# Dot products of ten edge groups: two additions each moved from VectorE to GpSimd

**Trace summary.** The page is one execution under the profiler, slowest core; times in us unless marked ns, Lnnn a source line. Parts: engine busy times, 40 slices in busy tenths (PEclk is TensorE's granted clock), DMA queues, the critical chain, the costliest instruction groups (busy, mean ns, idle before and its releaser), DMA issues.

```text
span 1451.7 us, 26791 instructions
## 1 busy us (share of the span) xinstructions
PE 1221.9 (84%) x7872; PEld 1070.8 (74%) x7872; DVE 1004.8 (69%) x2147; ACT 957.3 (66%) x2128; POOL 1016.1 (70%) x920
## 2 busy tenths in 40 slices
PE   2477678887499343999999999999999999999993
PEld 0244335555366143999999999999999999999993
DVE  7999997986499893755757655755755575556653
ACT  4788896885266363766767666766666776667662
POOL 7788688766477304777777766777776777778785
PEclk9977767999799676999999999999999999999997
DMA  9889976444666202423433422433422342233333
GB/s 331 236 266 284 287 203 145 72 70 49 163 218 216 93 10 84 106 47 48 103 48 55 105 44 47 104 52 49 107 47 44 48 109 48 47 45 55 51 55 41
DMA packets 131884, 153.54 MB, mean 106 GB/s; under 512 B 17164, under 2 KB 118604, under 8 KB 131680
## 3 DMA queue, kind: packets, MB, share of 16 engines
q0 software_dynamic: 51648, 64.60, 27.2%
q1 hardware_dynamic: 58512, 66.59, 14.2%
q10 hardware_dynamic: 21648, 21.49, 4.3%
HBM read 98.82 MB, written 53.81 MB: 105 GB/s over the span
## 4 chain that ended last, share of the span: by engine, by line
PE 52%; issue 4%; POOL 3%; ACT 2%; DMA 1%; DVE 0%; ACTq 0%; POOLq 0%; DVEq 0%
PE f_ps_y L1580 25%; PE f_ps_h L1568 24%; PE f_ps_x L1558 2%; POOL out L1459 1%; POOL xg L1441 1%; POOL sg L1445 1%; ACT h_all L1508 0%; ACT h_hi L1507 0%; DMA sg<-stat_rows,idx_row 0%; DMA sg<-stat_rows,idx_now 0%; ACT f_xn L1492 0%; ACT y_all L1518 0%; DMA out<-clean,put_now 0%; DVE h_lo L1618 0%; ACT w_hi L1335 0%
## 5 line engine op out<-in xcount | busy, mean ns | idle before, releaser
L1507 ACT ACTIVATE h_hi<-f_ps_h,c_b 128x384 fp32r<-128x384 f32 (+1 forms) x416 | 237.2, 570 | 262.9 <-PE f_ps_h L1568 262.9
L1618 DVE TENSOR_TENSOR h_lo<-h_all,h_hi 128x768 fp32r<-128x768 f32 (+1 forms) x208 | 184.1, 885 | 259.2 <-ACT h_all L1508 258.5
L1580 PE MATMUL f_ps_y<-w_hi,h_hi 128*128 128x256 f32 x1136 | 325.1, 286 | 0.7 <-DVE h_lo L1618 0.7
L1580 PE MATMUL f_ps_y<-w_lo,h_hi 128*128 128x256 f32 x1136 | 320.0, 282 | 0.0
L1580 PE MATMUL f_ps_y<-w_hi,h_lo 128*128 128x256 f32 x1136 | 319.9, 282 | 0.0
L1459 POOL DMA_INDIRECT out<-clean,put_now x159 | 263.0, 1654 | 56.8 <-issue 50.0
L1441 POOL DMA_INDIRECT xg<-out,idx_now x159 | 192.9, 1213 | 130.4 <-issue 120.0
L1568 PE MATMUL f_ps_h<-x_hi,w_hi 128*128 128x384 f32 (+1 forms) x832 | 271.8, 327 | 8.1 <-issue 3.5
L1568 PE MATMUL f_ps_h<-x_lo,w_hi 128*128 128x384 f32 (+1 forms) x832 | 269.4, 324 | 0.0
L1568 PE MATMUL f_ps_h<-x_hi,w_lo 128*128 128x384 f32 (+1 forms) x832 | 269.1, 323 | 0.0
L1508 ACT ACTIVATE h_all<-f_ps_h,c_b 128x384 f32<-128x384 f32 (+1 forms) x416 | 238.3, 573 | 0.0
(11 more groups left out here) (215 smaller groups left out, 2255.7 us busy)
## 6 DMA issues: line engine op xcount, KB each, us to landing
shared<-out SPq DMA_DIRECT2D x40, 512.0 KB, 3.4
w_raw<-in_w SPq DMA_DIRECT2D x16, 1024.0 KB, 7.4
xin<-in_x SPq DMA_DIRECT2D x24, 512.0 KB, 7.6
out<-xin ACTq DMA_DIRECT2D x24, 512.0 KB, 5.0
shared<-in_x SPq DMA_DIRECT2D x16, 512.0 KB, 5.5
out<-shared ACTq DMA_DIRECT2D x16, 512.0 KB, 5.5
dst_row<-in_dst SPq DMA_DIRECT2D x20, 256.0 KB, 4.6
xg<-out,idx_now POOLq DMA_INDIRECT x159
```

The costliest lines, as they stand in the source:

```text
L1507: nc.scalar.activation(h_hi[:, f, :n * P], ps_h[:, f % SLOTS, :n * P], ACT.Relu, bias=b1[:, e, f:f + 1])
L1580: ins = nc.tensor.matmul(ps_y[:, i], x[:, f, i * P:(i + 1) * P], weights[s][:, w], start=i != 1 and f == 0 and n == 0, stop=f == KF - 1 an ...
L1618: tt(h_lo[:, pair, :n * P], h_all[j % 2][:, :, :n * P], h_hi[:, pair, :n * P].bitcast(F32), ALU.subtract).then_inc(h_lo_ready, 1)
```

**Starting point.**

| what | value |
|---|---|
| median of 3 runs | 1450.41 us (1445.53 to 1452.19) |
| the profiled execution, its own time | 1453.49 us |
| its span in the trace | 1451.7 us |
| busy in the span: PE, DVE, ACT, POOL | 1221.9, 1004.8, 957.3, 1016.1 us |
| busy from 255 to 290 us (35 us): PE, DVE, ACT, POOL | 30.20, 34.67, 29.82, 27.93 us, granted clock 1.00 |
| busy from 290 to 325 us: PE, DVE, ACT, POOL | 30.64, 29.70, 28.55, 24.08 us, granted clock 0.95 |
| the two additions on DVE, L715 and L720 | 498 ns each (median), 20 of each |
| indirect writes L418 | 80, first at 127.0 us, last at 369.9 us |

**Reference program.**

```python
s = node_features[:, :MUL][sender]
v = node_features[:, MUL:].reshape(-1, MUL, 3)[sender]
dot = jnp.einsum('eui,ei->eu', v, sh1)
crs = jnp.cross(v, sh1[:, None, :])
m0 = (w[:, 0] * s + w[:, 3] * dot * inv_sqrt3) * inv_sqrt2
m1 = (w[:, 1, :, None] * s[:, :, None] * sh1[:, None, :] + w[:, 2, :, None] * v + w[:, 4, :, None] * crs * inv_sqrt2) * inv_sqrt3
agg0 = jax.ops.segment_sum(m0, receiver, num_segments=NN) / AVG_NEIGH
```

**Modification.** For groups 10 to 19 GpSimd performs the two additions, into one of two buffers `dot`, and raises `dot_ready`. It does so for group g+2 just before the write of group g. VectorE keeps its own additions for groups 0 to 9; for the others it waits for `dot_ready` ahead of the multiplication by `w(3)`. The buffer of zeros shares the memory of the second `dot` buffer.

```diff
+        dot = [tmp_f, sb("dot", [P, GT, MUL])]
-        zero = sb("zero", [P, D])
+        zero = dot[1][:].rearrange("p t c -> p (t c)")
...
+            def dots(g):
+                xv = y[g % 2][:, :, :, MUL:].rearrange("p t j (u i) -> p t j u i", i=3)
+                pool.wait_ge(y_ready, g + 1)
+                pool.wait_ge(msg_ready, max(g - 1, STEPS))
+                chain.link(nc.gpsimd.tensor_tensor(dot[g % 2][:], xv[:, :, 1, :, 0], xv[:, :, 2, :, 1], ALU.add))
+                nc.gpsimd.tensor_tensor(dot[g % 2][:], dot[g % 2][:], xv[:, :, 3, :, 2], ALU.add).then_inc(dot_ready, 1)
+                pool.wait_ge(dot_ready, g - STEPS + 1)
...
             for g in range(EG):
+                if STEPS <= g + 2 < EG:
+                    dots(g + 2)
                 scatter(g)
...
-                chain.mark(tt(tmp_d[:], xv[:, :, 1, :, 0], xv[:, :, 2, :, 1], ALU.add))
+                own_dot = g < STEPS
+                if own_dot:
+                    chain.mark(tt(tmp_d[:], xv[:, :, 1, :, 0], xv[:, :, 2, :, 1], ALU.add))
...
-                chain.wait(3)
-                chain.mark(tt(tmp_f[:], tmp_d[:], xv[:, :, 3, :, 2], ALU.add))
+                if own_dot:
+                    chain.wait(3)
+                    chain.mark(tt(tmp_f[:], tmp_d[:], xv[:, :, 3, :, 2], ALU.add))
...
-                chain.mark(tt(tmp_d[:], tmp_f[:], w(3), ALU.mult))
+                if not own_dot:
+                    v.wait_ge(dot_ready, g - STEPS + 1)
+                chain.mark(tt(tmp_d[:], tmp_f[:] if own_dot else dot[g % 2][:], w(3), ALU.mult))
```

More of the change, by code:

```diff
@@ L274, in edge_and_node_block @@
         w_taken = sem("w_taken")
+        dot_ready = sem("dot_ready")
         row_ready = sem("row_ready")
@@ L421, in scatter @@
                     ).then_inc(scattered[g % 2], 16)
+            def dots(g):
[5 more added lines that the diff above has]
+                pool.wait_ge(dot_ready, g - STEPS + 1)
             nc.gpsimd.memset(minus_half[:], -0.5)
-            nc.gpsimd.memset(zero[:], 0.0).then_inc(cleared, 1)
+            nc.gpsimd.memset(zero, 0.0).then_inc(cleared, 1)
             pool.wait_ge(edges_in, 32)
@@ L431, in _ @@
             for t in range(2 * GT):
-                pool.dma_start(trash_v[t], zero[:]).then_inc(scattered[t % 2], 16)
+                pool.dma_start(trash_v[t], zero).then_inc(scattered[t % 2], 16)
             node_scales(1)
```

**After the run.** New time over old: 1.012, so slower.

| | before | after |
|---|---|---|
| median, us | 1450.24 (1445.53 to 1452.19) | 1466.7 (1466.37 to 1467.99) |
| ratio, 95% interval | | 1.012 (1.0095 to 1.0145) |
| profiled execution, own time / span, us | 1453.49 / 1451.7 | 1467.99 / 1466.2 |
| last transform on TensorE starts, us | 359.42 | 368.74 |
| last indirect write starts, us | 369.95 | 385.91 |

The kernel is 1.2% slower. The edge stage ends 15.9 us later (the reload), and the span is 14.5 us longer, so the loss lies in this stage. What follows the reload takes 1078.0 us before and 1076.6 us after.

What follows compares the result with a forecast made beforehand. The prediction took the loop of TensorE and ScalarE, 11.53 us per group, to set the pace. VectorE's relief gained 0 and GpSimd's lag lost 2.6 us, giving 1453 us, range 1447 to 1460.

Steps and rivals of the forecast that it cites:

- no measurable change: Whole kernel: time within 0.5% of before, chance 0.74; slower by over 0.5% had 0.20, faster 0.06.
- What bounds the stage before the change: Edge stage: TensorE and ScalarE's loop sets the 11.53 us period; VectorE's shed 1.0 us per group gains nothing.
- The price of the additions: GpSimd, per group: each addition estimated at 0.9 to 1.2 us, a pair with its waits about 2.2 us.
- the additions fill that idle time and exceed it: GpSimd behind the root: additions cover the 1.1 to 1.2 us idle for a landing; cycle becomes about 11.5 us.
- 9.0 + 2.2 + 0.3 = 11.5 us: GpSimd's cycle: 9.0 us from first write to root's end, about 2.2 for the pair with waits; about 11.5 us.
- Behind the last root GpSimd recovers: GpSimd after group 15: without roots it makes up its lag of up to 1 us per group; TensorE's loss stays.
- Delays TensorE by some 2 to 3 us: Edge stage: GpSimd's late start and lag use up 3.1 us of slack, then cost TensorE 2 to 3 us in all.

**Why the prediction was wrong.**

It forecast 1453 us, within 1447 to 1460, and no measurable change as the likeliest case; the kernel took 1466.7 us.

**Main cause.** GpSimd's own program became longer than TensorE's period, and the write-out of the edge stage queues behind it. One GpSimd cycle (a group's four writes, the reciprocal roots, the sum and the idle time between them) was 10.1 us before the change and 13.3 us after, against TensorE's 11.53 us. In the six cycles from group 8 to group 14 GpSimd lost 14.2 us, with 1.9 us before them; the last write started 16.0 us later, and the span grew by 14.5. With the same two additions on GpSimd but their result unused, so that no engine waited for them, TensorE kept its old pace (last transform at 360.2 against 359.4 us) and the kernel still took 1476.6 us, with the last write at 395.4 us; 5.1 us of that lateness were there ahead of the first sum, 20.4 us arose behind it. With the additions cut to 128x4 elements and every wait kept, the last write started only 1.45 us later than before the change and the kernel took 1450.5 us (ratio 1.000, 0.9989 to 1.0012). Some 5 us of that were gained elsewhere, as the part behind the edge stage took 1072.9 us instead of 1078.0; the messages of this kernel lack most of the new sums, and its experts ran fewer matmuls.

**What bounds the stage before the change: right.** TensorE and ScalarE set the period, and VectorE's 1.0 us per group was slack. With VectorE's additions left out and nobody doing them, the last write started at 370.3 us against 370.0. The time was 0.4% lower, but outside this stage: the part behind it took 1074.3 us instead of 1078.0, with 1128 instead of 1136 matmuls in each of three products of the experts. These messages lack the new sums, which may change the routing; no run isolates that.

**The price of the additions: about right.** The forecast had 0.9 to 1.2 us each; they took 0.97 and 0.80 us in the groups with roots, 1.83 us for the pair with the gap between them. Behind the last root the first one was recorded with 1.55 us, 0.5 us of it beside the last write, so the pair added 2.0 us there. VectorE took 0.50 us for each. The Trainium skill, GPSIMD Engine Reference, section 3.1, puts a GpSimd add of two inputs, over 2048 elements, at roughly twice VectorE's time; the trace agrees in the groups with roots, with 1.6 to 1.9 times.

**The step that failed: "the additions fill that idle time and exceed it".** The forecast counted a GpSimd cycle of about 11.5 us, just inside TensorE's period. For that it took the 1.1 us of idle time before each write for a wait until the previous group's writes had landed, as the row's releaser said, which the additions would cover. It was not such a wait. Two of these gaps before the change:

```profile
272.12 1.56 POOL L418 DMA_INDIRECT out<-rows,upd_row  x1 [0.30 <-issue]
...
274.06 1.04 POOL L390 TENSOR_TENSOR edge_rstd<-edge_var,minus_half 128x4 f32<-128x4 f32 x1
276.20 1.62 POOL L418 DMA_INDIRECT out<-rows,upd_row  x1 [1.11 <-DMA out<-rows,upd_row]
...
282.92 1.53 POOL L418 DMA_INDIRECT out<-rows,upd_row  x1 [0.30 <-issue]
...
285.24 1.15 POOL L390 TENSOR_TENSOR edge_rstd<-edge_var,minus_half 128x4 f32<-128x4 f32 x1
287.45 1.61 POOL L418 DMA_INDIRECT out<-rows,upd_row  x1 [1.07 <-DMA out<-rows,upd_row]
```

The gaps behind the root are nearly constant (1.06 to 1.24 us in five groups), while the distance to the previous write's start varies from 4.08 to 4.53 us. They stand behind arithmetic: where a write follows a gather or another write, 0.30 us is idle, as at the first write of group 8 before the change. With the additions, which end in a wait, the gaps became 2.17 to 2.55 us. So the cycle was not 9.0 + 2.2 + 0.3 = 11.5 us but 9.2 + 1.8 + 2.3 = 13.3 us. With the last wait taken out the idle time was 1.1 to 1.5 us and the kernel took 1461.6 us; with the two register reads moved ahead of the additions it was 1.1 to 1.3 us and the kernel took 1462.1. Both give back about 8 us at the last write.

**"Behind the last root GpSimd recovers": wrong as well.** Without roots a cycle with a sum took 12.6 us once and then 11.5 to 11.9 us, so nothing was caught up. The 3.9 us of idle time that GpSimd showed in these groups before the change was used up by the sums, which added 2.0 us behind the last write, and their idle time of 2.2 us. With the sums of only the last four groups moved, the kernel took 1456.9 us (ratio 1.0025, 1.001 to 1.0039). With either the last wait out or the reads moved, these cycles took 10.7 to 11.1 us, and GpSimd did recover there.

**"Delays TensorE by some 2 to 3 us": 9.3 us.** The forecast had the first sum come 3.4 us after VectorE asked for it; VectorE waited 6.8 us: it asked at 238.3 us and not near 244, and the sum was there at 245.1. TensorE had to wait for VectorE four times for the weights, 0.15 to 1.40 us, and once, at the last group, 2.44 us for the messages. Two of the waits cost more than themselves: behind 1.40 and 1.22 us the period was 15.9 and 15.7 us instead of 11.5. There the granted clock fell to a mean of 0.67, between the levels of 1.2 and 2.4 GHz, and the aggregation took 7.2 us instead of 4.6. Behind the wait of 1.10 us the clock stayed at 1.00 and the period was 12.7 us. The Trainium skill, TensorE: Matmul & The Clock Gate, part 1, describes that the array's clock is gated down when TensorE has not been busy. The two falls agree: from 256 to 262 us, ahead of the first of them, TensorE was busy 4.11 of 6.00 us.

This loss is real but hidden behind GpSimd's. The last group's rows were ready at 372.3 us, and GpSimd, still at the writes of the group before, started on them at 380.3. The two losses overlap: with the 7.0 us that lay before the change between the rows' being ready (363.0) and the last write's start (370.0), an estimate for a GpSimd that kept up is a last write at 379.3 us, 9.3 us later than before instead of 16.0. No run shows TensorE's loss by itself.

**What to carry to other kernels.**

Before work is moved to an engine that "has idle time", add up one of its cycles with every gap in it and compare that with the period of the stage; a gap that stays the same when its supposed releaser moves is latency of that engine's own program, and new work in front does not fill it. A wait at the end of the moved work keeps the engine from running ahead: here it cost about 1.1 us of idle time per group beside 1.8 us of arithmetic. To tell occupancy from coupling, leave the work on the engine and let nobody read its result; then keep the waits and shrink the work. Here these two runs together decided the cause. And see whether a kernel that leaves part of the work out changes the data, and with it the work of a later stage.

**What the runs showed of the hardware.**

- **GpSimd's indirect writes were longer in the traces with a busier VectorE.** Between 245 and 345 us the 24 writes out of `rows` took 1640 to 1691 ns on average in the three traces with VectorE busy 81 to 83 us, and 1700 to 1957 ns in the five with 88 to 92 us. They do not go up in step (1700 ns at 89.5 us, 1957 ns at 89.7), so something else is in it too. Single writes reached 3.2 us against 1.53 at the least. The runs do not show which of VectorE's instructions do it.
- **A 128x4 addition on GpSimd took 0.20 us or 1.42 us** in the same kernel. The long one began at 264.39 us together with VectorE's three subtractions from `y` (L738), which ran for 1.36 us. The Trainium skill, SBUF — State Buffer, section "SBUF: two separate sides", says that a VectorE operation with two inputs in SBUF and a GpSimd operation that reads SBUF exclude each other for a whole instruction; the two durations fit that, but no run isolates it.
- **Between the end of GpSimd's last arithmetic instruction and its next indirect write lay about 1.1 us** (0.93 to 1.5 us in five traces), with register reads or without them between the two, and 2.2 us or more where a semaphore wait and then the reads stood there. Between two indirect writes in a row there was 0.30 us, also where two register reads lay between them (groups 18 and 19 after the change).
